# Graph attention on eight cores: stage orders set anew, own rows in one contiguous piece, roots split between two engines

**Profiler page.** The page is one execution under the profiler, slowest core; times in us unless marked ns, Lnnn a source line. Parts: engine busy times, 40 slices in busy tenths (PEclk is TensorE's granted clock), DMA queues, the critical chain, the costliest instruction groups (busy, mean ns, idle before and its releaser), DMA issues.

```text
span 212.4 us, 2250 instructions; the slowest of 8 cores (200.6 to 212.4 us)
## 1 busy us (share of the span) xinstructions
PE 118.7 (56%) x488; PEld 59.1 (28%) x489; DVE 123.1 (58%) x603; ACT 112.3 (53%) x158; POOL 79.1 (37%) x157
## 2 busy tenths in 40 slices
PE   0070854759663066640986337975775748685720
PEld 0020112232310041120232122453352536453610
DVE  0049819839672028332259677396988895579360
ACT  5303779777653055583796579546115334665210
POOL 8805100000637005313147768043456488410200
PEclk9999975785965555555589655796588855799555
DMA  5699999999999899998999742000010121000000
GB/s 164 188 329 327 338 353 335 335 350 333 344 311 98 204 300 350 355 316 244 344 344 327 178 153 67 0 2 0 14 28 25 30 45 34 8 17 19 16 18 17
DMA packets 8796, 38.55 MB, mean 182 GB/s; under 512 B 1626, under 2 KB 3930, under 8 KB 4554
## 3 DMA queue, kind: packets, MB, share of 16 engines
q1 hardware_dynamic: 7530, 35.81, 50.1%
q0 software_dynamic: 1248, 2.56, 8.5%
HBM read 37.82 MB, written 0.52 MB: 180 GB/s over the span
## 4 chain that ended last, share of the span: by engine, by line
DMA 50%; PE 11%; DVE 10%; ACT 9%; POOL 8%; issue 6%; SPq 4%; DVEq 0%; ACTq 0%; POOLq 0%
DMA adj_ring<-adj 50%; ACT mask_ring L643 4%; ACT work L669 3%; PE bank L1142 3%; POOL work L607 3%; POOL root L619 3%; PE bank L1239 2%; SPq L484 2%; PE bank L1220 2%; DVE work L944 1%; POOL less_mean L617 1%; DVE work L922 1%; ACT work L682 1%; POOL less_mean L621 1%; ACT xT L678 1%
## 5 line engine op out<-in xcount | busy, mean ns | idle before, releaser
L643 ACT ACTIVATE mask_ring<-adj_ring,neg_half 128x2048 bf16<-128x2048 int32 x33 | 65.8, 1999 | 52.0 <-DMA adj_ring<-adj 49.0
L1142 PE MATMUL bank<-mask_ring,pack_w 128*128 128x512 bf16 x132 | 52.0, 535 | 26.1 <-ACT mask_ring L643 26.0
L607 POOL DMA_INDIRECT work<-x,idx x39 | 40.2, 1032 | 66.7 <-DVE idx L905 57.8
L793 DVE MAX8 V<-bank 128x8 f32<-128x64 f32 (+2 forms) x72 | 15.6, 282 | 24.5 <-PE bank L1142 12.2
L1142 PEld LDWEIGHTS bank<-mask_ring,pack_w 128*128 128x128 bf16 x132 | 12.6, 117 | 54.9 <-ACT mask_ring L643 34.1
L669 ACT ACTIVATE work<-work,less_mean,root 128x128 f32<-128x128 f32 x39 | 16.3, 481 | 12.1 <-POOL less_mean L621 12.1
L1220 PE MATMUL bank<-xT,w_z 128*128 128x384 f32 (+2 forms) x26 | 16.1, 711 | 9.2 <-ACT xT L678 8.6
L1239 PE MATMUL bank<-work 128*128 128x127 f32 (+2 forms) x78 | 13.8, 333 | 6.7 <-ACT work L692 4.0
L1140 PE MATMUL bank<-cell_no,cell_w 3*128 3x512 bf16 x18 | 10.0, 554 | 10.8 <-ACT mask_ring L643 10.4
L1209 PE MATMUL bank<-ident,work 128*128 128x128 f32 x39 | 8.6, 342 | 12.8 <-ACT xT L678 7.1
L1239 PEld LDWEIGHTS bank<-work 128*128 128x128 f32 x78 | 12.3, 240 | 8.8 <-ACT work L692 6.6
(11 more groups left out here) (153 smaller groups left out, 197.9 us busy)
## 6 DMA issues: line engine op xcount, KB each, us to landing
adj_ring<-adj SPq DMA_DIRECT2D x32, 1024.0 KB, 25.3
adj_ring<-adj_heavy SPq DMA_DIRECT2D x1, 1024.0 KB, 5.9
work<-x,idx POOLq DMA_INDIRECT x39, 6.3
x_own<-x_rows SPq DMA_DIRECT2D x1, 576.0 KB, 12.3
out<-x_own SPq DMA_DIRECT2D x7, 63.5 KB
w_y<-w SPq DMA_DIRECT2D x1, 64.0 KB, 5.6
out<-x_own SPq DMA_DIRECT2D x1, 59.0 KB
a_sb<-a SPq DMA_DIRECT2D x2, 0.5 KB, 7.2
```

The source lines that it names most:

```text
L607: pool.indirect_dma_start(out=G[:, e, :], out_offset=None, in_=x[:, :], in_offset=bass.IndirectOffsetOnAxis(ap=idx[:, e:e + 1], axis=0), b ...
L643: nc.scalar.activation(mask_ring[:, q % RING, :], adj_ring[:, q % RING, :], ACT.Sign, bias=neg_half[:, 0:1]).then_inc(act_mask, 1)
L793: last = nc.vector.max(keys_of(n)[:, i, 0, k0:k0 + 8], segs[:, m, :, :])
L1142: last = nc.tensor.matmul(bank, pack_w[:, c * (QC // CELLS) + k, :], of_bank(mask_ring[:, q % RING, k * CELLS:(k + 1) * CELLS], bk), start ...
```

**Old kernel.**

| what | value |
|---|---|
| time, median of 3 runs | 210.81 us (209.89 to 213.01) |
| the profiled execution | 214.14 us; its slowest core spans 212.4 us, the others 200.6 to 207.9 |
| busy: TensorE, VectorE, ScalarE, GpSimd | 118.7, 123.1, 112.3, 79.1 us |
| chain that ended last, by engine | DMA 50%, TensorE 11%, VectorE 10%, ScalarE 9%, GpSimd 8%, issue 6%, the sync queue 4% |
| HBM read | 37.82 MB |
| transfer of the own rows | 576 KB, 12.3 us from issue to landing |

**Reference program.**

```python
# x: (8192, 128) fp32, adj: (8192, 8192) int32, 0 or 1 (edge i-j drawn with p ~ 0.000488 w_i w_j, w falls with the number)
h0 = relu(layernorm(x))
h = h0 @ W                                     # W: 128 x 128
e = leaky_relu((h @ a_src)[:, None] + (h @ a_dst)[None, :], 0.2)
valid = (adj > 0) & (h.sum(axis=1) != 0)[None, :]
att = where(valid, softmax(where(valid, e, -1e9), axis=1), 0)
L = valid.sum(axis=1)
attention = where(att >= 1e-4, att, 0) * L[:, None]
attention = where((att.max(axis=1) > 1e-4)[:, None], attention, 0)
out = x + elu(h + attention @ h)
```

**Change tried.** The tables of VectorE, ScalarE, TensorE and GpSimd are permuted; the table of the sync engine stays. The own rows of x, which were laid out tile by tile (so that each of the 128 partitions read nine pieces of 512 bytes), are laid out by partition (one piece of 4608 bytes each), and their load is issued behind the four quarters of tile 1 and no longer ahead of them. In each root stage VectorE now adds epsilon to the variance and negates the mean, both of which GpSimd did before; GpSimd keeps the power and the product. The own stage is split in the same way. Some buffers of small size are renamed and the place of one constant changes.

```diff
--- before.py
+++ after.py
@@ -91,39 +91,39 @@
         row, part = row + rows, part + rows * spread
 
 
-VECTOR_ORDER = """own 0, keys 0, keys 1, decode 0, keys 2, keys 3, bounds 0, decode 1, keys 4, bounds 1, keys 5, rank
-                  0, rank 1, pick 0, keys 6, pick 1, keys 7, decode 2, pick 2, stats 0, keys 8, pick 3, keys 9, decode
-                  3, pick 4, keys 10, bounds 2, keys 11, stats 1, rank 2, z 0, stats 2, pick 5, stats 3, pick 6, stats
-                  4, bounds 3, keys 12, keys 13, rank 3, decode 4, pick 7, rank 4, bounds 4, keys 14, z 1, pick 8,
-                  keys 15, stats 5, max 0, decode 5, keep 0, z 2, keys 16, keys 17, z 3, stats 6, stats 7, z 4, max 1,
-                  elu 0, z 5, rank 5, keep 1, pick 9, z 6, decode 6, bounds 5, stats 8, rank 6, z 7, max 2, pick 10,
-                  rank 7, keep 2, bounds 6, elu 1, z 8, pick 11, stats 9, max 3, rank 8, keep 3, pick 12, elu 2, stats
-                  10, max 4, stats 11, keep 4, elu 3, z 9, max 5, stats 12, keep 5, elu 4, z 10, max 6, z 11, keep 6,
+VECTOR_ORDER = """keys 0, keys 1, decode 0, keys 2, keys 3, decode 1, keys 4, bounds 0, rank 0, own 0, pick 0, keys 5,
+                  decode 2, keys 6, bounds 1, rank 1, keys 7, pick 1, stats 0, pick 2, keys 8, pick 3, keys 9, decode
+                  3, pick 4, stats 1, bounds 2, rank 2, keys 10, pick 5, stats 2, stats 3, keys 11, stats 4, z 0, pick
+                  6, stats 5, keys 12, bounds 3, rank 3, z 1, keys 13, rank 4, decode 4, pick 7, z 2, max 0, stats 6,
+                  keys 14, pick 8, z 3, keys 15, keep 0, decode 5, z 4, max 1, bounds 4, rank 5, stats 7, rank 6, keys
+                  16, pick 9, keep 1, z 5, keys 17, stats 8, decode 6, z 6, bounds 5, rank 7, max 2, elu 0, pick 10,
+                  keep 2, z 7, stats 9, pick 11, max 3, bounds 6, rank 8, elu 1, stats 10, pick 12, keep 3, z 8, max
+                  4, elu 2, stats 11, keep 4, z 9, max 5, elu 3, stats 12, keep 5, z 10, max 6, elu 4, keep 6, z 11,
                   max 7, elu 5, keep 7, z 12, max 8, elu 6, keep 8, elu 7, elu 8, flags 0"""
-SCALAR_ORDER = """mask 0.0, mask 1.0, mask 1.1, mask 1.2, mask 1.3, own_norm 0, mask 2.0, mask 2.1, mask 2.2, mask
-                  2.3, mask 3.0, own_T 0, mask 3.1, own_y 0, mask 3.2, own_T 1, mask 3.3, mask 4.0, mask 4.1, mask
-                  4.2, own_y 1, own_T 2, mask 4.3, mask 5.0, mask 5.1, mask 5.2, own_y 2, mask 5.3, norm 0, mask 6.0,
-                  mask 6.1, turned 0, mask 6.2, mask 6.3, norm 1, mask 7.0, norm 2, mask 7.1, mask 7.2, turned 1, mask
-                  7.3, norm 3, mask 8.0, norm 4, mask 8.1, turned 2, mask 8.2, turned 3, mask 8.3, exp 0, norm 5,
-                  turned 4, att 0, att 1, turned 5, norm 6, sums 0, norm 7, turned 6, exp 1, elu 0, turned 7, att 2,
-                  att 3, att 4, norm 8, sums 1, exp 2, turned 8, att 5, elu 1, att 6, sums 2, exp 3, norm 9, att 7,
-                  elu 2, turned 9, sums 3, exp 4, norm 10, norm 11, att 8, elu 3, turned 10, exp 5, sums 4, norm 12,
-                  turned 11, att 9, elu 4, exp 6, sums 5, turned 12, exp 7, att 10, elu 5, sums 6, att 11, exp 8, elu
-                  6, sums 7, att 12, elu 7, sums 8, elu 8"""
-TENSOR_ORDER = """pack 0.0, pack 1.0, pack 1.1, pack 1.2, pack 1.3, own_turn 0, bounds 0, pack 2.0, pack 2.1, pack
-                  2.2, pack 2.3, own_turn 1, own 0, bounds 1, pack 3.0, pack 3.1, lists 0, pack 3.2, pack 3.3,
-                  own_turn 2, lists 1, own 1, pack 4.0, lists 2, pack 4.1, pack 4.2, pack 4.3, lists 3, own 2, pack
-                  5.0, lists 4, pack 5.1, pack 5.2, pack 5.3, turn 0, bounds 2, z 0, pack 6.0, pack 6.1, lists 5, pack
-                  6.2, lists 6, pack 6.3, bounds 3, turn 1, pack 7.0, pack 7.1, lists 7, pack 7.2, pack 7.3, z 1,
-                  bounds 4, turn 2, lists 8, turn 3, pack 8.0, pack 8.1, pack 8.2, pack 8.3, z 2, turn 4, att 0, z 3,
-                  att 1, turn 5, z 4, sums 0, turn 6, product 0, z 5, turn 7, z 6, lists 9, att 2, bounds 5, z 7, att
-                  3, att 4, sums 1, lists 10, turn 8, product 1, bounds 6, z 8, att 5, lists 11, att 6, sums 2,
-                  product 2, lists 12, att 7, turn 9, sums 3, z 9, product 3, att 8, turn 10, sums 4, z 10, product 4,
-                  turn 11, att 9, z 11, sums 5, turn 12, product 5, att 10, z 12, sums 6, att 11, product 6, sums 7,
-                  att 12, product 7, sums 8, product 8"""
-POOL_ORDER = """own 0, gather 0, gather 1, gather 2, root 0, gather 3, gather 4, root 1, root 2, gather 5, gather 6,
-                root 3, root 4, gather 7, gather 8, root 5, root 6, root 7, finish 0, gather 9, root 8, gather 10,
-                finish 1, gather 11, root 9, gather 12, finish 2, root 10, root 11, finish 3, root 12, finish 4,
+SCALAR_ORDER = """mask 0.0, mask 1.0, mask 1.1, mask 1.2, mask 1.3, mask 2.0, mask 2.1, mask 2.2, mask 2.3, mask 3.0,
+                  mask 3.1, mask 3.2, mask 3.3, own_norm 0, mask 4.0, mask 4.1, mask 4.2, own_T 0, mask 4.3, mask 5.0,
+                  norm 0, mask 5.1, own_T 1, own_y 0, mask 5.2, own_y 1, mask 5.3, own_T 2, mask 6.0, turned 0, mask
+                  6.1, norm 1, own_y 2, mask 6.2, mask 6.3, norm 2, turned 1, mask 7.0, norm 3, turned 2, mask 7.1,
+                  mask 7.2, norm 4, mask 7.3, norm 5, turned 3, mask 8.0, exp 0, turned 4, mask 8.1, mask 8.2, mask
+                  8.3, norm 6, att 0, exp 1, att 1, turned 5, norm 7, sums 0, turned 6, turned 7, att 2, att 3, norm
+                  8, att 4, turned 8, exp 2, elu 0, sums 1, norm 9, att 5, exp 3, turned 9, elu 1, att 6, norm 10,
+                  sums 2, att 7, exp 4, elu 2, sums 3, turned 10, norm 11, att 8, exp 5, elu 3, sums 4, turned 11,
+                  norm 12, exp 6, att 9, elu 4, turned 12, sums 5, exp 7, att 10, elu 5, sums 6, att 11, exp 8, elu 6,
+                  sums 7, att 12, elu 7, sums 8, elu 8"""
+TENSOR_ORDER = """pack 0.0, pack 1.0, pack 1.1, pack 1.2, pack 1.3, bounds 0, pack 2.0, pack 2.1, pack 2.2, pack 2.3,
+                  pack 3.0, lists 0, pack 3.1, pack 3.2, bounds 1, pack 3.3, own_turn 0, lists 1, pack 4.0, pack 4.1,
+                  pack 4.2, lists 2, own 0, pack 4.3, lists 3, own_turn 1, pack 5.0, pack 5.1, lists 4, own 1,
+                  own_turn 2, pack 5.2, bounds 2, pack 5.3, turn 0, lists 5, own 2, pack 6.0, pack 6.1, z 0, pack 6.2,
+                  lists 6, turn 1, pack 6.3, bounds 3, z 1, turn 2, pack 7.0, lists 7, z 2, pack 7.1, pack 7.2, turn
+                  3, lists 8, pack 7.3, z 3, turn 4, pack 8.0, z 4, pack 8.1, bounds 4, att 0, pack 8.2, pack 8.3, att
+                  1, lists 9, turn 5, sums 0, turn 6, z 5, product 0, turn 7, att 2, z 6, att 3, bounds 5, att 4, turn
+                  8, z 7, lists 10, sums 1, lists 11, z 8, product 1, bounds 6, att 5, turn 9, lists 12, att 6, sums
+                  2, att 7, product 2, z 9, sums 3, turn 10, product 3, att 8, z 10, sums 4, turn 11, product 4, att
+                  9, z 11, turn 12, sums 5, att 10, product 5, z 12, sums 6, att 11, product 6, sums 7, att 12,
+                  product 7, sums 8, product 8"""
+POOL_ORDER = """own 0, gather 0, gather 1, root 0, gather 2, gather 3, gather 4, root 1, gather 5, root 2, root 3,
+                root 4, gather 6, root 5, gather 7, root 6, gather 8, root 7, gather 9, root 8, finish 0, gather 10,
+                root 9, gather 11, finish 1, root 10, gather 12, finish 2, root 11, finish 3, root 12, finish 4,
                 finish 5, finish 6, finish 7, finish 8"""
 SYNC_ORDER = """load 1, load 2, load 3, load 4, load 5, load 6, load 7, load 8, store 0, store 1, store 2, store 3,
                 store 4, store 5, sums 0, store 6, store 7, store 8"""
@@ -138,7 +138,7 @@
 
 def build(nc):
     x = nc.dram_tensor("x", (N, D), FP32, kind="ExternalInput").ap()
-    x_rows = nc.dram_tensor("x_rows", (NTILE, P, D), FP32, kind="ExternalInput").ap()
+    x_rows = nc.dram_tensor("x_rows", (P, NTILE, D), FP32, kind="ExternalInput").ap()
     adj = nc.dram_tensor("adj", (LIGHT, QUARTERS, P, QC), I32, kind="ExternalInput").ap()
     adj_heavy = nc.dram_tensor("adj_heavy", (P, HEAVY_COLS), I32, kind="ExternalInput").ap()
     adj_heavy_rows = nc.dram_tensor("adj_heavy_rows", (QUARTERS, P, QC), I32, kind="ExternalInput").ap()
...
@@ -474,7 +476,6 @@
             sp.dma_start(w_sb, w).then_inc(w_in, 16)
             sp.dma_start(a_sb[:, 0:1], a[D:2 * D, :]).then_inc(w_in, 16)
             sp.dma_start(a_sb[:, 2:3], a[0:D, :]).then_inc(w_in, 16)
-            sp.dma_start(x_own[:, :, :], x_rows.rearrange("t p d -> p t d")).then_inc(x_own_in, 16)
 
             def load(t):
                 for c in range(QUARTERS):
@@ -482,6 +483,8 @@
                     if q >= RING:
                         wait_mask(sp, q - RING)
                     sp.dma_start(adj_ring[:, q % RING, :], adj[t - 1, c]).then_inc(adj_in[q % RING], 16)
+                if t == 1:
```

(45 more changed lines are left out.)

**Outcome.** Run time went down by 6.7%.

The changed kernel took 199.44 us (median of four runs, 196.66 to 201.26) against 211.63 us before; the ratio is 0.933, with a 95% interval of 0.915 to 0.952. A second set, taken beside the last experiment, gave 200.61 against 214.47 us, ratio 0.933 (0.923 to 0.943). The forecast was 205.5 us with 200 to 211 as its range: the direction was right, and the gain of about 12 us was more than twice what was forecast.

The account below looks back on a forecast made before the run. The prediction took the adjacency stream to bound the first 125 us and the order of stages the rest. Its terms, 2 + 1.5 + 2 = 5.5 us from 210.8, gave 205.3; it predicted 205.5 us, range 200 to 211.

Parts of the forecast that it names:

- The first 125 us: Up to 125 us the adjacency stream binds; afterwards engines wait in turn for stages their tables put late.
- The stream's head: Own rows no longer ahead of the quarters, in 128 pieces: about 2 of 3.17 us issue won, kept to stream's end.
- The roots: Some six root stages on or beside the chain, each net 0.2 to 0.5 us cheaper: 1 to 2 us.
- The order: New tables refill gaps, with earlier normalization and pick 9 before the first elu: 1 to 3 us, the least sure term.
- the fullest stretch: Window at 150 to 165 us in the tail, VectorE about 2.4 of 15 us free; basis for the order's 1 to 3.
- The way to slower: Norm 0 before mask 5.1 lacks its gather, stalling the stream some 8 us: near 216 us; slower by over 2%, chance 0.11.
- The three terms: Earlier stream head, cheaper root stages and new order, summed as 2 + 1.5 + 2 = 5.5 us gained.

Follow-up runs that it names:

- the last experiment: New tables and late load of the own rows in long pieces, whole root stage on GpSimd, against the kernel before: 201.21 us, ratio 0.934.

**Why the prediction was right in direction and too small in size.**

The main cause, shown: the new tables shorten the stretch from the start of the last mask to the end (the tail). Alone, with the old load and the old roots, they took the tail from 80.2 us to 69.7, where the whole change has 67.4, though they also moved the last mask 3.7 us later. The kernel took 203.99 us with them against 214.09 on the same chip (ratio 0.970, 0.960 to 0.979), and the mean span of the eight cores fell from 205.3 to 198.5 us, where the whole change has 195.0. Of the 6.7 percentage points that the whole change took off the ratio (0.933), the tables alone are 3.0, less than half. The rest came only together with the tables: with the late load of the own rows added they gave 0.934, all of the change's 0.933, and with the split roots added 0.957, while in the old tables the load alone gave 1.010 and the split roots alone 1.011. The load and the roots together in the old tables were not run.

- **The first 125 us.** The forecast had them bound by the adjacency stream, and the rest by the order of the stages. Right: the last mask stood at 125.1 us before and 127.6 after, and the engines' busy times hardly changed. The Trainium skill (PSUM — Partial Sum Buffer, Engine vs sequencer instructions) says that ScalarE, VectorE and GpSimd take their queues strictly first in, first out and that matrix multiplications also start in order; for ScalarE the trace agrees: where a copy had been put ahead of three of the last four masks, ScalarE stood 4.62 us before one of these copies while the quarter behind it was ready.
- **The stream's head.** The forecast took 2 us of the first quarters' issue and carried them to the end, since the chain of waits ran through the stream to 123 us. The head was won, and more than 2 us: the second mask starts at 12.3 us instead of 16.8. The step that failed is the carrying: the lead was 3.9 us at the 21st mask, gone at the 25th (98.8 against 98.1 us), and the last was 2.5 us late. With the load moved alone it was lost in the same place (79.4 against 83.1 us at the 21st mask, 97.7 against 98.1 at the 25th), and the kernel took 211.30 us (ratio 1.010). In the new tables the load is worth something: putting it back gave 203.12 us, ratio 0.957, against 200.61 us, ratio 0.933, on the same chip. So the 2 us are near these 2.5 by luck: they don't come by the road that the forecast named, and in the old tables they aren't there.
- **The roots.** Forecast 1 to 2 us. In the tail that size is seen three times, each in one profiled execution: 80.2 to 77.8 us in the old tables, 69.7 to 68.0 in the new ones with the early load, 69.2 to 67.2 with the late one. In the time nothing can be told: alone the split gave a ratio of 1.011 (0.978 to 1.044), and in the new tables with the late load the kernel took 201.21 us without it and 200.61 with it. The operations taken from GpSimd were short, and the power itself, which stayed, is most of the stage (0.90 us each).
- **The order.** Forecast 1 to 3 us, argued from VectorE's free 2.4 us in the fullest stretch of 15. This is the term that was mis-sized: the tail fell by 10.5 us with the tables alone, 6.8 us net of their later last mask. The fullest stretch was the wrong one to read. Over the whole tail VectorE stood idle for 26.2 of 80.2 us before and 17.0 of 67.4 after, and with the tables alone 3.7 us of its work moved ahead of the last mask (73.0 us there instead of 69.3), where it had room. The pin could have been read from the table: TensorE's scores of chunks 2, 3 and 4 stood behind the pack of the last quarter, so the maximum of tile 1 came 10.8 us after the last mask and now comes 1.5 us after it. Putting the scores of chunks 3 and 4 and the maximum back behind the last quarter, together with TensorE's turns of chunk 0's attention, lengthened the tail from 67.4 to 74.4 us and the time to 207.84 us (ratio 0.975).
- **The way to slower.** The forecast feared that a normalization moved ahead of a mask holds the ring of loads. In the changed kernel that did not happen: the normalization waited for nothing on any of the eight cores, and ScalarE's waits ahead of the masks were for the transfers. It did happen in a partial reordering that moved the scores of chunks 2 to 4 ahead in the old tables, by copies that waited for TensorE: tail 72.5 us, 7.7 less, but last mask 134.9, 9.8 later (5.6 of it among the last four masks, where the copies wait), and 215.05 us, no gain.

The three terms at their upper ends give 7 us, or 203.8, and the range went down to 200 us; the measured 199.44 missed that by half a microsecond, because the order's share was allowed too little.

Left open: why the transfers slow down in the middle of the stream, by which the lead of the early load is lost; and by what road the load is still worth about 2% in the new tables when its last mask stands no earlier. The profiled executions (last mask at 128.8 us with the early quarters and 128.0 without, mean span 196.1 and 196.0) don't show it.

**What to carry to other kernels.**

Where a stream is followed by a tail, cut the trace at the stream's last item and list, for each engine, what work is still left and which of it needed that item. Work that stands behind the last item only by its place in a table is the gain, and what it waits for must be early too: here a move of the scores on three engines, without their producers, shortened the tail by 7.7 us and held the stream by 5.6. Don't price a reordering by the idle share of the fullest window, and don't carry a lead at the head of a stream to its end without following it.

**What the runs showed that was not expected.**

In the changed kernel the transfers moved 313 to 322 GB/s on each core over the first 65 us (303 to 310 before), but less in the middle: 282 GB/s from 65 to 85 us and 278 from 85 to 105, means over the cores, against 306 and 312 before. Over these 40 us that is some 1.2 MB, about one quarter of adjacency; by this estimate it is about the lead that is lost there. From 85 to 105 us, core 2 of the changed kernel:

```profile
85.00:105.00 20.00, 11.88 (x42) 5.46 (x42) 6.71 (x36) 10.36 (x10) 6.19 (x9) 0.59 0.98 247
```

and core 4 of the kernel before:

```profile
85.00:105.00 20.00, 9.81 (x24) 3.10 (x22) 6.95 (x34) 12.36 (x11) 4.74 (x7) 0.50 1.01 313
```

The transfer engines count as full in both (0.98 and 1.01) and yet move 247 and 313 GB/s. A full share is thus no proof of full speed.

The slowing goes with the tables and with the load, each by itself. Each row is one profiled execution, means over the cores, mask starts in us:

| kernel | 21st mask | 25th mask | last mask | GB/s from 65 to 105 us |
|---|---|---|---|---|
| before | 83.1 | 98.1 | 125.1 | 309 |
| late load alone | 79.4 | 97.7 | 126.3 | 290 |
| new tables alone | 84.9 | 101.5 | 128.8 | 283 |
| new tables and split roots | 84.2 | 100.8 | 128.0 | 285 |
| changed | 79.2 | 98.8 | 127.6 | 280 |
| changed, again | 80.0 | 99.9 | 128.8 | 279 |

In the same tables, old or new, the late load leads by 4 to 5 us at the 21st mask and by nothing that can be told at the last; and the new tables are 1 to 3 us later at the 25th mask than the old ones with the same load. What slows the transfers there wasn't tried. The Trainium skill (DMA: Bandwidth & Descriptors, Specifications) puts the limit of HBM for one core at about 358 GB/s; the fastest slices of the page after reach 351 to 358, so the trace agrees with it as an upper end:

```profile
GB/s 146 204 324 326 351 358 333 352 333 337 358 327 345 160 290 336 283 204 118 320 340 352 260 329 223 118 15 0 39 3 28 41 35 38 12 18 22 19 17 17
```
